# The wait for a full score tile is put on the masked maximum, without a semaphore instruction of its own

## The chip, the cores and the metric

One NeuronCore of a Trainium2 chip runs the whole program. The metric is the device time of one execution in microseconds (us); the engines are PE (TensorE, matmuls), PEld (its weight loads), DVE (VectorE), ACT (ScalarE), POOL (GpSimd) and SP (SyncE, which issues DMAs). DVEq and the like are an engine's instruction sequencer.

## What is computed

Four layers follow one another on 4 batches of 256 tokens with 256 channels, in float32: a decoder layer with masked self-attention and cross-attention (16 heads of 16 each), a latent attention over 512 keys with an int mask (16 heads), a grouped-query attention with an additive mask (32 query heads, 8 key heads), and an RWKV-like layer with a scan. Only the softmax of the four attentions matters here:

```
scores = einsum('bhqd,bhkd->bhqk', q, k) * scale
scores = scores * mask - 10000.0 * (1.0 - mask)      # or + mask, or where(mask, scores, -inf)
probs  = softmax(scores, axis=-1)
ctx    = einsum('bhqk,bhkd->bhqd', probs, v)
```

## The kernel before

Two batches are in work at once (two streams, s = 0 and 1, in two rounds). Each stream has two threads of steps: "main" (projections, exponentials, products, MLPs, the last layer) and "maxima". Every engine runs all steps of all four threads in one fixed order, written out by hand in the table TURNS. So an engine never picks what is ready: it goes through its list and waits at semaphores.

The maxima thread computes the row maxima of the scores ahead of the exponentials. For each tile "A" PE multiplies q and k of one or two heads into a PSUM bank psS (L851; 128 queries by 512 score columns: two heads of 256 keys, or one head of 512 keys in the latent attention) and raises sA_full. DVE waits for sA_full (L1464) and runs one tensor_tensor_reduce per head (L1468): it adds the mask to the scores and takes the maximum of each row. In the profile each of these is a CUSTOM_DVE_ANT_0, called a maximum below, with a DVE_READ_ACCUMULATOR2_ANT that writes the result to rmax. The last of a tile raises sA_max, by which PE gets the bank back. The four psS banks go round through all tiles and through the other matmul outputs of both streams. A part of an attention has 16 tiles (32 in the latent attention); the grouped-query attention has two parts. That makes 96 tiles a batch, 384 in all, and 640 maxima.

After a part's tiles, "m" (L1474 to L1492) turns the maxima into a bfloat16 table, PE transposes it (L860), "M" copies it out of PSUM (L1497), and the main thread's tiles "B" (raw scores on PE L896, mask on DVE L1520 and L1524, maximum taken off on PE L912, exponential on ACT L1189, product on PE L927) use it.

A wait written ahead of an instruction stands on that instruction. The helper alone() (L1331 to L1333) issues a semaphore instruction that raises alone_done, which nobody waits for; where a wait is written ahead of alone(), it stands on this semaphore instruction. alone() is called in stats() ahead of bn_aggr (L1396) and in tile() ahead of the maxima (L1465).

Of the kernel before, what the change touches and what calls it, by code (L numbers as in the profile page):

```python
# [77 lines left out]
def maxima_steps(a):  # L78

    steps = []  # L80
    for p in range(PARTS[a]):
        tiles = [f"A{a}.{p}.{i}" for i in range(TILES[a])]
        if p:
            tiles[AHEAD:AHEAD] = [f"M{a}.{p - 1}", f"F{a}.{p - 1}"]
        steps += tiles + [f"m{a}.{p}"]
    return steps + [f"M{a}.{PARTS[a] - 1}", f"F{a}.{PARTS[a] - 1}"]
# [154 lines left out]
def position(step, kind):  # L241
    return tuple(int(x) for x in step[1:].split(".")) if step[0] == kind and step.count(".") == (kind != "e") + 1 else None
# [69 lines left out]
def build(nc, arg, out):  # L312
# [144 lines left out]
    with ctx:  # L457
# [45 lines left out]
        def bank(*use):  # L503
            return psS[USE[use] % BANKS]
# [814 lines left out]
        def _(dve):  # L1319
# [3 lines left out]
            def link(it, ins):  # L1323

                links[0] += 1
                ins.then_inc(dve_link.sem, 1)
                dve.wait_ge(dve_link.sem, links[0])
# [3 lines left out]
            def alone():  # L1331

                dve.sem_inc(alone_done.sem, 1)  # L1333

            def full(it, z, n):
                dve.wait_ge(lin_full.sem, LIN_N[z.s, it, n] + 1)
                return bank(z.s, it, "lin", n)
# [108 lines left out]
            def maxima(it, z):  # L1446
                lk = lambda ins: link(it, ins)
                for a, (name, h, _, _, keys, mode) in enumerate(ATT):
                    ht = 512 // keys

                    def tile(p, i):
                        qc, hh = divmod(i * ht, HEADS[a])
                        h0 = p * HEADS[a] + hh
                        madd = s_add[:, :] if a == 0 else z.c_add
                        if keys == S:
                            madd = madd[:, qc * S:qc * S + S]
                        if p == 0 and i == 0:
                            if a == 0:
                                dve.wait_ge(sm_ok.sem, 1)
                            if mode == "key":  # L1460
                                dve.wait_ge(z.km_add.sem, z.km_add.at(it, 1))
                            if mode == "add":
                                dve.wait_ge(z.gm_in.sem, z.gm_in.at(it, 2))
                        dve.wait_ge(sA_full.sem, A_TILE[z.s, it, a, p, i] + 1)  # L1464
                        alone()  # L1465
                        for j in range(ht):
                            t = bank(z.s, it, "max", a, p, i)[:, j * keys:j * keys + keys]
                            ins = dve.tensor_tensor_reduce(t, t, madd, 1.0, NEG, ALU.add, ALU.max,  # L1468
                                                           z.rmax[:, qc * 32 + h0 + j:qc * 32 + h0 + j + 1])
                        ins.then_inc(sA_max.sem, 1)  # L1470

                    def negated(p):
                        h0, h1 = p * HEADS[a], (p + 1) * HEADS[a]
                        dve.wait_ge(sA_max.sem, A_DONE[z.s, it, a, p, TILES[a] - 1] + 1)  # L1474
                        rm = z.rmax[:, :].rearrange("p (c h) -> p c h", c=2)[:, :, h0:h1]
                        nm = z.nmax[:, :].rearrange("p (c h) -> p c h", c=2)[:, :, h0:h1]
                        if mode == "mul":

                            rows = s_row if a == 0 else z.c_row
                            for qc in range(C):  # L1480
                                ins = dve.tensor_scalar(rm[:, qc, :], rm[:, qc, :], rows[:, qc:qc + 1],
                                                        rows[:, 2 + qc:3 + qc], ALU.subtract, ALU.mult)
                            lk(ins)
                            for qc in range(C):
                                ins = dve.tensor_scalar(nm[:, qc, :], rm[:, qc, :], rows[:, qc:qc + 1], -1.0,
                                                        ALU.add, ALU.mult)
                            lk(ins)
                        else:
                            lk(dve.tensor_scalar(nm, rm, -1.0, None, ALU.mult))
                        mt = z.mtok[:, :].rearrange("p (c n) -> p c n", c=2)  # L1490
                        lk(dve.tensor_copy(mt[:, :, h0:h1], nm))
                        dve.tensor_tensor(mt[:, :, 32 + h0:32 + h1], nm, mt[:, :, h0:h1], ALU.subtract  # L1492
                                          ).then_inc(z.nm_ok.sem, 1)

                    def turned(p):
                        t = full(it, z, f"{name}_m{p}")
                        dve.tensor_copy(z.mT[p][:, :], t[:, :].bitcast(BF)[:, 0:S]).then_inc(lin_dve.sem, 1)  # L1497

                    for step in maxima_steps(a):
                        if step[0] != "F":  # L1500
                            yield step
                        if step[0] == "A":
                            tile(*position(step, "A")[1:])
                        elif step[0] == "m":
                            negated(int(step.split(".")[1]))
                        elif step[0] == "M":
                            turned(int(step.split(".")[1]))
# [335 lines left out]
```

## Time and profile before

| | us |
|---|---|
| median of 3 runs | 1314.9 |
| lowest, highest run | 1310.66, 1319.76 |
| profiled execution | 1311.57 |
| its span, first to last instruction | 1309.8 |
| DVE busy in it | 851.4 (65%) |
| PE busy in it | 985.1 (75%) |
| TensorE clock granted, mean | 0.837 |

The profile is of one execution. Busy time counts compute instructions; semaphore instructions are not counted, but the chain of work that ended last and the view of one line list them (as DVEq). In the chain, "issue" is time in which the engine waited for nothing that the profile shows.

### The profile page before, as it was taken

The numbers are of one execution on the slowest core, as the hardware profiler recorded it, in microseconds if no ns is written. First come the engines' busy times: TensorE is split into PE (matmuls) and PEld (weight loads), VectorE is DVE, ScalarE is ACT, GpSimd is POOL, SyncE is SP. The second block draws the span as 40 slices with busy tenths as digits, with TensorE's granted clock in tenths as the row PEclk, the third lists the DMA queues.
The fourth block names the chain that finished last, engine by engine and source line by source line (L and its number), as shares of the span: only waits on it lengthen the run. The fifth ranks groups of instructions, "written<-read, shape, count | busy, mean of one in ns | idle before, by whom it ended". The sixth has DMA issues, their size and how long they took to land.

```text
span 1309.8 us, 15659 instructions
## 1 busy us (share of the span) xinstructions
PE 985.1 (75%) x5560; PEld 615.9 (47%) x5560; DVE 851.4 (65%) x2468; ACT 415.8 (32%) x809; POOL 90.8 (7%) x115
## 2 busy tenths in 40 slices
PE   3587667788878577696765776978878886877786
PEld 2244423573457243475552443536714662446664
DVE  3977667429621778788669867772494128878775
ACT  1033113320762177321120330332207622861203
POOL 2001300120001100000020000001100020000000
PEclk9697758996899679898785986868959995897888
DMA  6601720067003500000074006000950042000000
GB/s 218 127 1 65 180 50 1 1 169 178 19 1 70 147 2 2 1 1 1 16 209 98 1 13 137 1 1 5 237 107 18 1 100 53 2 2 1 1 1 16
DMA packets 45117, 73.61 MB, mean 56 GB/s; under 512 B 5920, under 2 KB 36512, under 8 KB 42408
## 3 DMA queue, kind: packets, MB, share of 16 engines
q1 hardware_dynamic: 38752, 48.86, 17.3%
q0 software_dynamic: 6144, 22.29, 5.1%
q10 hardware_dynamic: 144, 1.47, 0.3%
q8 instruction: 44, 0.72, 0.2%
q14 instruction: 33, 0.27, 0.1%
HBM read 58.15 MB, written 14.25 MB: 55 GB/s over the span
## 4 chain that ended last, share of the span: by engine, by line
PE 45%; DVE 29%; issue 9%; ACT 9%; DMA 6%; SPq 1%; POOL 1%; DVEq 0%; POOLq 0%; ACTq 0%
PE psS L800 11%; PE psO L927 7%; DVE psS L1468 5%; PE psB L896 5%; ACT pt L1189 4%; PE psS L807 4%; PE psS L851 3%; PE psS L976 3%; PE psB L909 3%; DVE psB L1520 3%; DVE rmax L1468 2%; DVE stk L1697 2%; DVE psB L1524 2%; PE psS L828 2%; PE psB L912 2%
## 5 line engine op out<-in xcount | busy, mean ns | idle before, releaser
L1189 ACT ACTIVATE pt<-psB 128x512 f32<-128x512 f32 x320 | 185.9, 600 | 352.0 <-PE psB L912 263.3
L1468 DVE CUSTOM_DVE_ANT_0 psS<-psS,pm 128x256 f32<-128x256 f32 (+1 forms) x512 | 232.7, 525 | 42.3 <-PE psS L851 41.5
L851 PE MATMUL psS<-stk 96*128 96x256 bf16 (+1 forms) x640 | 180.7, 396 | 73.7 <-DVE rmax L1468 27.2
L896 PE MATMUL psB<-stk 98*128 98x256 bf16 (+1 forms) x768 | 153.5, 304 | 29.3 <-ACT psB L1201 10.6
L851 PEld LDWEIGHTS psS<-stk 96*128 96x128 bf16 x640 | 61.0, 114 | 179.3 <-DVE rmax L1468 114.9
L800 PE MATMUL psS<-actT,place 128*128 128x256 f32 x448 | 118.8, 420 | 27.9 <-issue 10.2
L927 PE MATMUL psO<-pt,pm 128*32 128x256 f32 x1536 | 114.9, 421 | 20.3 <-ACT oh L1207 15.0
L896 PEld LDWEIGHTS psB<-stk 98*128 98x128 bf16 (+1 forms) x768 | 69.3, 106 | 98.3 <-ACT pt L1189 26.2
L800 PEld LDWEIGHTS psS<-actT,place 128*128 128x128 f32 x448 | 91.8, 211 | 48.7 <-issue 24.0
L1416 DVE TENSOR_TENSOR res<-psS,res 128x512 f32<-128x512 f32 x24 | 16.6, 691 | 144.5 <-PE psS L807 66.1
L703 POOL TENSOR_TENSOR rstd<-veps,mhalf 128x2 f32<-128x2 f32 x28 | 20.0, 715 | 1094.8 <-DVE veps L1400 900.9
L1468 DVE DVE_READ_ACCUMULATOR2_ANT rmax<- 128x1 f32 x640 | 89.1, 139 | 0.0
L912 PE MATMUL psB<-mT,hsel 128*128 128x256 bf16 x256 | 56.8, 309 | 32.0 <-DVE psB L1524 32.0
L927 PEld LDWEIGHTS psO<-pt,pm 128*32 128x32 f32 x1536 | 44.4, 116 | 64.9 <-ACT pt L1189 32.1
L828 PE MATMUL psS<-ident,tok 128*128 128x128 f32 x160 | 29.0, 310 | 45.4 <-DVE tok L1408 38.3
L1520 DVE TENSOR_TENSOR psB<-psB,pm 128x512 f32<-128x512 f32 x64 | 44.4, 698 | 28.5 <-PE psB L896 28.3
L976 PE MATMUL psS<-place,oh 128*128 128x256 f32 x256 | 57.1, 381 | 4.6 <-ACT oh L1215 4.6
L1520 DVE TENSOR_TENSOR psB<-psB,s_mT 128x512 f32<-128x512 f32 x64 | 44.6, 700 | 24.5 <-PE psB L896 24.4
L800 PE MATMUL psS<-pm,place 128*128 128x256 f32 x176 | 46.9, 425 | 12.9 <-DVE stk L1692 8.1
L1348 DVE CAST stk<-oh 128x512 bf16<-128x512 f32 (+2 forms) x32 | 15.4, 482 | 62.3 <-ACT oh L1156 57.3
L912 PEld LDWEIGHTS psB<-mT,hsel 128*128 128x128 bf16 x256 | 22.9, 105 | 67.2 <-DVE psB L1524 48.1
L976 PEld LDWEIGHTS psS<-place,oh 128*128 128x128 f32 x256 | 48.2, 190 | 13.0 <-ACT oh L1215 6.7
(191 smaller groups left out, 1448.6 us busy)
## 6 DMA issues: line engine op xcount, KB each, us to landing
scr_q<-stk SPq DMA_DIRECT2D x16, 384.0 KB, 3.0
stk<-scr_q SPq DMA_DIRECT2D x16, 384.0 KB
stk<-scr_q SPq DMA_DIRECT2D x16, 256.0 KB
place<-in_W_w POOLq DMA_DIRECT2D x4, 1024.0 KB, 7.6
place<-in_W_m POOLq DMA_DIRECT2D x4, 1024.0 KB, 6.5
stk<-scr_q SPq DMA_DIRECT2D x16, 128.0 KB
place<-in_W_w_qkv POOLq DMA_DIRECT2D x2, 768.0 KB, 5.8
scr_k0la<-stk SPq DMA_DIRECT2D x2, 768.0 KB, 6.5
```

Of the source, the lines that this page charges most:

```text
L800: mm = pe.matmul(t, w[:, kc, col:col + m], rhs[:, kc, :], start=(kc == 0), stop=(kc == n - 1))
L807: mm = pe.matmul(t, act[:, kc, tc * P:tc * P + P], w[:, kc, col:col + m], start=(kc == 0), stop=(kc == n - 1))
L828: mm = pe.transpose(t[:, fc * S + tc * P:fc * S + tc * P + P], src[:, tc * H + fc * P:tc * H + fc * P + P], ident[:, :])
L851: mm = pe.matmul(t[:, j * keys:j * keys + keys], qs[0:rows, h0 + j, qc * P:qc * P + P], ks[0:rows, (h0 + j) // per, :], start=True, stop=True)
L896: mm = pe.matmul(t[:, j * S:j * S + S], ks[0:full_rows, hh // per, c * P:c * P + P], qs[0:full_rows, hh, :], start=(j == 0 and mode != "ad ...
L909: pe.matmul(t[:, :], identb[:, :], mp[:, r, c:c + 1, :].broadcast_to([P, 2, S]), start=False, stop=False, skip_group_check=True)
L912: mm = pe.matmul(t[:, j * S:j * S + S], hsel[:, hh:hh + 1].broadcast_to([P, P]), z.mT[p][:, :], start=False, stop=True, skip_group_check=True)
L927: mm = pe.matmul(psO[32 * j:32 * j + 32, 0:S], z.value_columns(a, 2 * s + c, hh // per), src, start=(s == 0 and c == 0), stop=(2 * s + c = ...
L976: mm = pe.matmul(t[:, tc * H:tc * H + H], z.hT[:, f, tc * P:tc * P + P], w2[:, f, :], start=(f == 0), stop=(f == FC - 1))
L1189: act.activation(pt_tile(z, it, a, p, i // 4, i % 4), b_tile(z, it, a, p, i)[:, :], ACT.Exp, bias=bias).then_inc(p_full.sem, 1)
L1468: ins = dve.tensor_tensor_reduce(t, t, madd, 1.0, NEG, ALU.add, ALU.max, z.rmax[:, qc * 32 + h0 + j:qc * 32 + h0 + j + 1])
L1520: ins = dve.tensor_tensor(t, t, m[:, c:c + 1, :].broadcast_to([P, 2, S]), ALU.mult)
```

## The change

In tile() of the maxima thread, the call of alone() between the wait for sA_full and the maxima is taken out. The wait then stands on the first maximum of the tile. stats() keeps its call.

```
                         dve.wait_ge(sA_full.sem, A_TILE[z.s, it, a, p, i] + 1)
-                        alone()
                         for j in range(ht):
                             t = bank(z.s, it, "max", a, p, i)[:, j * keys:j * keys + keys]
                             ins = dve.tensor_tensor_reduce(t, t, madd, 1.0, NEG, ALU.add, ALU.max,
```

## Rows read from the trace of the kernel before

**Rows 1.** Page, part 1: engine, busy us (share of span), instructions.
```profile
PE 985.1 (75%) x5560; PEld 615.9 (47%) x5560; DVE 851.4 (65%) x2468; ACT 415.8 (32%) x809; POOL 90.8 (7%) x115
```

**Rows 2.** Page, part 4: the chain that ended last, by engine and by line.
```profile
PE 45%; DVE 29%; issue 9%; ACT 9%; DMA 6%; SPq 1%; POOL 1%; DVEq 0%; POOLq 0%; ACTq 0%
PE psS L800 11%; PE psO L927 7%; DVE psS L1468 5%; PE psB L896 5%; ACT pt L1189 4%; PE psS L807 4%; PE psS L851 3%; PE psS L976 3%; PE psB L909 3%; DVE psB L1520 3%; DVE rmax L1468 2%; DVE stk L1697 2%; DVE psB L1524 2%; PE psS L828 2%; PE psB L912 2%
```

**Rows 3.** View of lines L1333, L1398: count, duration min/median/max in ns, first and last start.
```profile
L1333 DVEq EVENT_SEMAPHORE  x408: 21/21/5433, 11.2 to 1293.3; - x136
L1398 DVE BATCH_NORM_AGGREGATE mv<-stat x48: 148/166/183, 11.3 to 1293.5; 128x2 f32<-128x6 f32 x48
```

**Rows 4.** View of line L1468: the maxima.
```profile
L1468 DVE CUSTOM_DVE_ANT_0 psS<-psS,pm x512: 417/464/733, 157.3 to 1143.5; 128x256 f32<-128x256 f32 x129, 128x512 f32<-128x512 f32 x42
L1468 DVE CUSTOM_DVE_ANT_0 psS<-psS,s_add x128: 415/463/467, 48.7 to 739.8; 128x256 f32<-128x256 f32 x128
```

**Rows 5.** Timeline, gap-free run: start us, us, engine line op [idle before <-releaser].
```profile
177.84 0.46 DVE L1468 CUSTOM_DVE_ANT_0 psS<-psS,pm 128x256 f32<-128x256 f32 x1
...
178.04 0.61 PE L851 MATMUL psS<-stk 96*128 96x256 bf16 x2 [0.16 <-DVE rmax L1468]
...
178.22 0.46 DVE L1468 CUSTOM_DVE_ANT_0 psS<-psS,pm 128x256 f32<-128x256 f32 x1
...
178.61 0.46 DVE L1468 CUSTOM_DVE_ANT_0 psS<-psS,pm 128x256 f32<-128x256 f32 x1
```

**Rows 6.** Waits of DVE: line waited for, us in total, times, longest us.
```profile
DVE psS L1468 <- PE psS L851: 43.0, 33, 5.7
```

**Rows 7.** Chain in order of time, start us, us: first and last such wake-up of 13.
```profile
174.79 0.62 PE psS L851 x2
175.41 0.03 issue
175.44 0.02 DVEq L1333
175.46 0.13 issue
175.58 0.30 DVE psS L1468
...
1133.82 0.02 DVEq L1333
1133.84 0.13 issue
```

**Rows 8.** Chain in order of time: a mask step that carries its wait itself.
```profile
184.42 0.44 PE psB L896 x2
184.89 0.71 DVE psB L1520
```

**Rows 9.** Timeline of DVE: the same operation at L1608, carrying a wait.
```profile
381.50 0.69 DVE L1416 TENSOR_TENSOR res<-psS,res 128x512 f32<-128x512 f32 x1 [15.49 <-PE psS L807]
382.23 0.42 DVE L1608 CUSTOM_DVE_ANT_0 oh<-res 128x256 f32<-128x256 f32 x1
```

**Rows 10.** Timeline of DVE: two instructions that carry waits, each behind a maximum.
```profile
60.50 0.46 DVE L1468 CUSTOM_DVE_ANT_0 psS<-psS,s_add 128x256 f32<-128x256 f32 x1
...
61.05 0.49 DVE L1481 TENSOR_SCALAR rmax<-rmax,s_row 128x16 f32<-128x16 f32 x2
...
64.27 0.46 DVE L1468 CUSTOM_DVE_ANT_0 psS<-psS,s_add 128x256 f32<-128x256 f32 x1
...
64.65 0.28 DVE L1497 COPY mT<-psS 128x256 bf16<-128x256 bf16 x1
```

**Rows 11.** Chain in order of time, in the run of rows 5.
```profile
177.94 0.28 issue
178.36 0.32 DVE psS L1468
178.71 0.28 issue
```

More of the change, by code:

```diff
@@ L1464, in tile @@
                         dve.wait_ge(sA_full.sem, A_TILE[z.s, it, a, p, i] + 1)
-                        alone()
                         for j in range(ht):
```

## The prediction

> **What bounds the kernel now.** I began with the busy times. PE is busy 75% of the span and DVE 65% [rows 1], so no engine is full, and the time is set by a path that changes engines. The chain that ended last says the same: PE 45%, DVE 29%, and of single lines the maxima take 5% (the operation) and 2% (its accumulator read) [rows 2]. So 7% of 1309.8 us, 92 us, is time in which the end hung on the line that the change touches. The reader should see that this is DVE work, which the change leaves as it is. What it can touch is only what stands between PE's full tile and the start of a maximum.
>
> Then I looked at the timeline for the two situations in which a maximum starts.
>
> In a gap-free run DVE is the slower side. PE waits for a bank and gets it at 178.04, so the maximum at 177.84 is the first of its tile, the one at 178.22 the second, and the one at 178.61 the first of the next tile [rows 5]. The step within a tile, where no semaphore instruction stands, is 178.22 - 177.84 = 0.38 us. The step across the tile boundary, where one stands, is 178.61 - 178.22 = 0.39 us, the same to the rounding. The semaphore instruction is invisible here: DVE's sequencer gets through it while the engine still works.
>
> In the other situation DVE is idle and waits for PE. That happens 33 times and comes to 43.0 us in all [rows 6]. The chain shows what follows when the tile is full: PE's matmuls end at 175.41, then 0.03, the semaphore instruction 0.02, another 0.13, and the maximum starts at 175.58 [rows 7]. That is 0.18 us of wake-up by its pieces. I went through the whole chain in order of time for this pattern: it occurs 13 times, the first at 175.44 and the last at 1133.82 [rows 7].
>
> **The change, part by part.** Removed: L1333 is reached 408 times and bn_aggr 48 times, two for each call of stats() [rows 3], so 408 - 24 = 384 of the calls are those ahead of the tiles. That agrees with the 512 + 128 = 640 maxima [rows 4]: 128 tiles of one (the latent attention's 32 a batch) and 256 of two. All 384 go; 24 stay. Nobody waits for what they raise, so no other wait changes.
>
> Moved: the wait goes from the semaphore instruction to the next instruction of the same engine. Nothing stood between the two, so it passes no other work and no queue; DVE issues no DMA. What is queued behind the wait is what was queued behind it before: the tile's maxima, then the next step of DVE's list. PE waits for them for its bank, and the steps that follow a part wait for its last maximum. The 12 or so first tiles of an attention that also wait for a mask may keep a semaphore instruction for the second wait; that is 12 of 384 and I leave it at nothing.
>
> The gain where DVE waits for PE. A mask step of DVE that carries its own wait shows the price of the new form: PE ends at 184.42 + 0.44 = 184.86 and the mask step starts at 184.89 [rows 8], 0.03 us against 0.18. Each wake-up gets shorter by 0.15 us. On the chain that is 13 x 0.15 = 2.0 us. Bounds: nothing, if every one of the 13 has another wait that ends just as late; and 33 x 0.15 = 5.0 us if all the wake-ups were on the path. I take 2.0, since the chain names the 13.
>
> The gain in gap-free runs: none, by the two equal steps [rows 5]. What hides the semaphore instruction there is the maximum before it, 0.46 us long. If that cover is gone, as after an idle stretch, it is one of the wake-ups above.
>
> The cost of the new form on this very operation. The trace has no tile maximum with a wait, but the same operation with a wait at L1608: the add ends at 381.50 + 0.69 = 382.19, and the operation that waits for it starts at 382.23 [rows 9], 0.04 us. So a wait on this operation wakes it as fast as on the mask step. And a wait that has long been met costs nothing behind a maximum: the copy at L1497 carries one and starts 64.65 - 64.27 = 0.38 us after the maximum [rows 10], as another maximum would. I take zero. The bound on the side of a loss is an instruction whose wait makes it start only when the accumulator has been written: L1481 starts 61.05 - 60.50 = 0.55 us after the last maximum [rows 10], so 0.17 later.
>
> The sum: 1311.57 (the profiled execution) - 2.0 = 1309.6 us. That execution lies 3.3 us below the median of the three runs; against the median it is 1314.9 - 2.0 = 1312.9, and I say 1313.
>
> Where the stalls go: PE gets its bank back 0.15 us sooner after such a wake-up. Each engine keeps its order of work, so an earlier start on one makes no later start on another through the semaphores.
>
> **The rivals.**
>
> A, nothing at all: 1314.9 us. The 13 wake-ups have neighbours that are as late. For it: the chain goes back to PE within a few maxima each time, and a tile started 0.15 sooner only helps if PE then waits for its bank. Against it: the first tiles of a run such as at 175.58 go over into a run in which PE waits for DVE [rows 5], and there 0.15 is 0.15. The Trainium skill has a rule that speaks for A (VectorE: DVE Perf Modes, "The DRAIN you can't avoid"): a semaphore after each of eight copies cost nothing over one semaphore at the end. By that rule alone the sum would be the time before, and the gap-free run agrees with it (0.38 and 0.39 us); the wake-up does not (0.18 against 0.03 us).
>
> B, the other side: a wait on the maximum holds the first one of every tile until the accumulator of the maximum before has been written. Its place is the gap-free run, its price 0.17 us a tile. A tile takes two steps, 0.76 us, so the 92 us of maxima on the chain are some 120 tiles, and 120 x 0.17 = 20 us: 1335. It makes the kernel slower by 1% from 13.1 / 120 = 0.11 us a tile. For it: the sequencer has one instruction to hold where it had a free-standing one. Against it: the copy at L1497, with a wait and behind a maximum, shows none of it [rows 10], and L1481 waits for exactly that accumulator, so its 0.17 is a true dependence.
>
> C, much more: the chain shows 0.28 us of "issue" for a tile in the gap-free run [rows 11], and issue is 9% of the chain, 118 us [rows 2]. If these 0.28 us were the semaphore instruction's doing, 120 tiles x 0.28 = 34 us would go: 1281. Against it: at 177.94 DVE is in the middle of a maximum (177.84 to 178.30) [rows 5], so the issue is the way the chain is drawn through releases that fall together, and no idle time.
>
> D, the change doesn't do what it says: the wait still gets a semaphore instruction of its own when the program is built. Then all stays, 1314.9. Against it: the mask step and L1608 carry theirs.
>
> **How the numbers follow.** A difference of about 1% (13 us) is what a measurement of this kernel can tell from no change. The forecast (gain of up to 5.0 us) has 0.62, A 0.25, B 0.06, C 0.04, D 0.03. Forecast, A and D lie within 1%: 0.62 + 0.25 + 0.03 = 0.90; C is faster by more, 0.04; B is slower by more, 0.06. The range needs to hold only cases within 1%. Below: the whole 5.0 us gained, and runs as far under their median as before (1314.9 - 1310.66 = 4.2): 1314.9 - 5.0 - 4.2 = 1305.7. Above: nothing gained, and runs as far over it as before (4.9): 1319.8. So 1306 to 1319.
>
> **What would show each step right or wrong.** The semaphore instruction at L1333 should be down to 24, or some 36. In the chain, PE L851 should go over to the maximum with about 0.03 us, not 0.18. The step across a tile boundary should stay 0.38; at 0.55 B is right. DVE's wait for L851 should lose about 0.15 us each time, some 5 us of its 43.0, unless PE becomes faster through it. The forecast is wrong if the gap-free step changes, if wake-ups don't shorten, or if PE's granted clock moves by more than the gain.

## The result, and the profile after

The changed kernel took 1305.32 us in the median (16 executions, 1298.74 to 1310.49) beside 1311.63 for the kernel before (16 executions, 1305.81 to 1319.76). The ratio is 0.9947, 95% interval 0.9927 to 0.9967. Measured twice more beside later experiments, it was 0.9995 (0.9967 to 1.0024) and 0.9956 (0.9932 to 0.9980). All 40 executions of the changed kernel have a mean of 1306.6 us (standard error 0.7), the 133 of the kernel before in the four later comparisons (the repeat e0 included) 1311.4 (0.3). So the gain is 4.8 us, 0.9963, with some 1.5 us to either side by the scatter of single executions, which spread over 12 us and more. Taken one by one against their own kernel before, the three means gain 6.9, 1.0 and 5.7 us, with errors of 1.2, 1.6 and 1.2 us: they differ by more than this scatter makes likely, and why is not known. So 1.5 us is the least that the gain is uncertain by.

The forecast was 1313 us, 1306 to 1319, with a gain of 2.0 us. The direction is right. The gain is over twice as large, and the median of the first measurement lies 0.7 us below the range.

The page of the changed kernel, span, busy times and the chain that ended last:

```profile
span 1303.5 us, 15288 instructions
...
PE 981.5 (75%) x5560; PEld 612.6 (47%) x5560; DVE 850.3 (65%) x2468; ACT 415.0 (32%) x809; POOL 90.9 (7%) x115
...
PE 44%; DVE 31%; ACT 10%; DMA 9%; issue 5%; SPq 1%; POOL 1%; DVEq 0%; POOLq 0%; ACTq 0%
PE psS L800 11%; DVE psS L1467 8%; PE psO L927 7%; ACT pt L1189 5%; PE psB L896 4%; PE psS L807 4%; PE psS L976 3%; PE psS L851 3%; DVE psB L1519 3%; PE psB L909 3%; DVE stk L1696 2%; DVE psB L1523 2%; DMA scr_q<-stk 2%; PE psS L828 2%; PE psB L912 1%
```

The work is the same, engine by engine [rows 1]; the maxima are now at L1467. "issue" went from 9% to 5% of the chain [rows 2], over 50 us, while the kernel gained 5. So most of that part of "issue" was no time that could be saved; in the gap-free run it stood beside a working DVE [rows 5, rows 11].

The views of the two lines with semaphore instructions, of the waits of DVE, and of DVE's timeline in the gap-free run that answers to [rows 5]:

```profile
L1333 DVEq EVENT_SEMAPHORE  x24: 21/21/21, 11.6 to 1288.1; - x24
L1464 DVEq EVENT_SEMAPHORE  x14: 21/21/50, 48.4 to 1106.9; - x14
```

```profile
DVE psS L1467 <- PE psS L851: 41.2, 32, 5.5
```

```profile
178.07 0.46 DVE L1467 CUSTOM_DVE_ANT_0 psS<-psS,pm 128x256 f32<-128x256 f32 x1
...
178.46 0.46 DVE L1467 CUSTOM_DVE_ANT_0 psS<-psS,pm 128x256 f32<-128x256 f32 x1
...
178.84 0.46 DVE L1467 CUSTOM_DVE_ANT_0 psS<-psS,pm 128x256 f32<-128x256 f32 x1
```

The 384 are gone [rows 3]; 14 stay at L1464, where a first tile waits for two things (the kernel before has one there). On these 14 the wait for sA_full is still on a semaphore instruction and not on the maximum. The step across the tile boundary is 0.39 us (178.07 to 178.46) and within the tile 0.38, as before. And the wake-up of [rows 7], now in the chain of the changed kernel in order of time:

```profile
174.78 0.62 PE psS L851 x2
175.41 0.02 issue
175.43 0.43 DVE psS L1467
```

From the end of the matmuls at 175.41 to the maximum it is 0.02 us, where it was 0.18. DVE's wait for L851 fell from 43.0 to 41.2 us [rows 6]. Other profiles give 44.6 us for the kernel before (e0) and 44.3 and 43.1 us for the changed kernel (g4, h3), so this total does not tell the two apart.

### The profile page after: what moved, and what is told of

The parts are those of the page before. It is cut to its first block, busy times and chain, and to the rows that moved or that the text cites. A ratio compares the mean times of both kernels' runs of the same rounds, so it can differ in the third digit from the quotient of the medians.

```text
span 1303.5 us, 15288 instructions
## 1 busy us (share of the span) xinstructions
PE 981.5 (75%) x5560; PEld 612.6 (47%) x5560; DVE 850.3 (65%) x2468; ACT 415.0 (32%) x809; POOL 90.9 (7%) x115
## 4 chain that ended last, share of the span: by engine, by line
PE 44%; DVE 31%; ACT 10%; DMA 9%; issue 5%; SPq 1%; POOL 1%; DVEq 0%; POOLq 0%; ACTq 0%
PE psS L800 11%; DVE psS L1467 8%; PE psO L927 7%; ACT pt L1189 5%; PE psB L896 4%; PE psS L807 4%; PE psS L976 3%; PE psS L851 3%; DVE psB L1519 3%; PE psB L909 3%; DVE stk L1696 2%; DVE psB L1523 2%; DMA scr_q<-stk 2%; PE psS L828 2%; PE psB L912 1%
## 5 line engine op out<-in xcount | busy, mean ns | idle before, releaser
L1467 DVE CUSTOM_DVE_ANT_0 psS<-psS,pm 128x256 f32<-128x256 f32 (+1 forms) x512 | 232.5, 525 | 40.7 <-PE psS L851 40.3
L851 PE MATMUL psS<-stk 96*128 96x256 bf16 (+1 forms) x640 | 177.1, 390 | 73.3 <-DVE rmax L1467 26.7
L851 PEld LDWEIGHTS psS<-stk 96*128 96x128 bf16 x640 | 59.9, 112 | 177.1 <-DVE rmax L1467 112.5
L1467 DVE DVE_READ_ACCUMULATOR2_ANT rmax<- 128x1 f32 x640 | 89.1, 139 | 0.0
```

The lines of the kernel that those rows point to most:

```text
L851: mm = pe.matmul(t[:, j * keys:j * keys + keys], qs[0:rows, h0 + j, qc * P:qc * P + P], ks[0:rows, (h0 + j) // per, :], start=True, stop=True)
```

## Experiments

All are compared with the kernel before on the same chip. "Time added" is the mean over the executions less 1306.6 us, the mean of the changed kernel; the error given is the standard error of this difference. "Late starts" are worked out from the trace: for each of the 384 tiles, the start of its first maximum less the later of two moments, the full tile's signal plus 0.02 us and the start that the instruction ahead of it on DVE allows (its end less the overlap seen in gap-free runs). In before's profile 53 starts are late, by 7.3 us in all. 20 of them, with 2.8 us, stand on the chain that ended last; 33, with 4.5 us, don't. In the changed kernel 0.9 us is left, most of it at tiles whose wait stayed on a semaphore instruction.

### The kernel before once more

> The kernel before, run again, for the spans and granted clocks of many executions. Theory W (nearly every late start of a tile's first maximum counts, on or off the chain of one profile): ratio 1.000, and a mean granted clock within 0.002 of the changed kernel's 0.840, so that the clock explains nothing of its gain. Rival K (13 wake-ups on the chain give 2.0 us, the rest of the 6 to 7 us is a higher granted clock of TensorE): a mean clock 0.004 or more below 0.840. Rival I (the instruction itself costs, some 0.018 us for each of 384): says nothing on this run.

Measured: 0.9979 (0.9954 to 1.0005), mean granted clock 0.838. It shows how far apart two measurements of one kernel lie. The mean clock of all executions of before is 0.8375 and of the changed kernel 0.8387, with errors of 0.0004 and 0.0006. The 12 executions of this run alone fix the mean to 0.0014, so they can't tell 0.002 from 0.004. All together differ by 0.0012 (error 0.0007): the 0.004 of rival K does not fit, and a smaller share of the clock is not excluded.

### The instruction kept, the wait moved

```
                         ins.then_inc(sA_max.sem, 1)
+                        alone()          # e1: behind the tile's last maximum
```

> The wait stands on the first maximum, as in the changed kernel, and the semaphore instruction is kept, but behind the tile's last maximum, where no wait stands on it. So the count of 408 semaphore instructions is that of before, and the wake-up is that of after. W and K: ratio 0.995 (some 6.6 us faster than before). I: 1.000, since all 384 instructions are still there.

The view of line L1333 and the chain at a wake-up:

```profile
L1333 DVEq EVENT_SEMAPHORE  x408: 21/21/21, 11.2 to 1288.4; - x136
```

```profile
173.67 0.62 PE psS L851 x2
174.30 0.02 issue
174.32 0.04 DVE psS L1467
```

Measured: 0.9964 (0.9935 to 0.9993). All 408 instructions are there and the gain is there as well (0.6 us, error 1.5, off the changed kernel), so it is not the instruction but where the wait stands.

### Five instead of one

```
                         dve.wait_ge(sA_full.sem, A_TILE[z.s, it, a, p, i] + 1)
+                        for _ in range(5):
+                            alone()
```

> Five semaphore instructions behind the wait instead of one. The wake-up of 0.18 us gets longer by four times the step from one to the next, an estimate of 0.05 us each from the 0.02 us that one takes in the rows and the 0.15 that one adds to a wake-up as bounds: 0.38 us. W: 46 late starts x 0.20 = 9 us slower than before (1.007), or more if further starts become late. K: 13 x 0.20 = 2.6 us slower (1.002). I: 4 x 6.9 = 28 us slower (1.021).

The view of line L1333, and the chain at a wake-up:

```profile
L1333 DVEq EVENT_SEMAPHORE  x1944: 21/21/5981, 11.1 to 1312.5; - x195
```

```profile
177.13 0.62 PE psS L851 x2
177.75 0.03 issue
177.78 0.02 DVEq L1333
177.80 0.08 issue
177.88 0.02 DVEq L1333
...
178.17 0.13 issue
178.30 0.23 DVE psS L1469
```

Measured: 1.0121 (1.0086 to 1.0156), clock 0.830. From one semaphore instruction to the next it is 0.09 us, though each is shown with 0.02, and the wake-up is 0.55 us (177.75 to 178.30). 76 starts are late, by 29.8 us; the time added is 20.8 us (error 2.2), 0.7 us for each us of late start. The estimate of 0.05 us a step was too low by half, so 9 us over the kernel before were expected and some 16 came (0.0121 of 1312). Over the changed kernel, by the measured step, "every late start counts" gives 29 us and "only 13 wake-ups count" 7 us (13 x 0.53), where 20.8 were measured. Neither holds.

### The same five, by groups of tiles

```
+                        if (z.s, it, a, p, i) in ON_CHAIN:    # f1; OFF_CHAIN: f2; not in LATE: f3
+                            for _ in range(5):
+                                alone()
```

> The changed kernel, with five semaphore instructions (which make a wake-up 0.54 us instead of 0.02) only at the 20 tiles whose late start lies on the chain of before's profile: 20 tiles x some 0.5 us = up to 10 us. Theory W (every late start counts, wherever the one chain runs): 10 us above the changed kernel, ratio to before 1.002 or 1.003. Theory P (only the late starts on the chain count): the same 10 us. Both leave the clock as it is.

Measured: 1.0072 (1.0045 to 1.0099), clock 0.832.

> The same five at the other 33 tiles that start late in before's profile, which that chain does not pass. W: 33 x 0.5 = 16 us above the changed kernel, ratio to before 1.007. P: within 2 us of the changed kernel, 0.995 or 0.996. A middle (say 5 us, 0.999) would mean that about a third of them are near enough to the path.

Measured: 0.9983 (0.9964 to 1.0002), clock 0.840.

> The same five at the remaining 331 tiles, where the maximum of before starts straight behind other work of DVE: 1655 semaphore instructions. W and P: all hidden behind the maximum before, as in the gap-free run, so the changed kernel's time (0.995), or up to 3 us over it where a tile of these now comes late. Rival I (each instruction costs some 0.01 to 0.02 us by itself): 1655 x 0.014 = 23 us above, ratio 1.012.

Measured: 0.9993 (0.9976 to 1.0011), clock 0.840.

| tiles | late starts added, us | time added, us | per us |
|---|---|---|---|
| f1: 20 on the chain | 10.1 | 14.3 (error 1.9) | 1.4 |
| f2: 33 late, off the chain | 12.9 | 3.3 (1.3) | 0.3 |
| f3: 331 others | 10.8 | 4.7 (1.2) | 0.4 |
| sum | 33.8 | 22.3 | |
| e2: all | 28.9 | 20.8 (2.2) | 0.7 |

So the chain of one profile does tell where a late start hurts, but not exactly: off the chain a quarter to half of it still comes through. On the chain it costs more than itself. In f3 five instructions, 0.46 us, no longer hide everywhere behind the maxima: close to 50 starts became late there.

How a late start can cost more than itself is seen in f1 at the tile (1, 0, 0, 0, 5), that is stream 1, round 0, attention 0, part 0, tile 5. TensorE's timeline and granted clock by stretches, of the changed kernel:

```profile
77.39 0.38 PE L896 MATMUL psB<-stk 96*128 96x256 bf16 x2
79.44 0.82 PE L909 MATMUL psB<-s_parts,identb 128*128 128x512 bf16 x3 [1.67 <-DVE psB L1519]
80.10 0.38 PE L912 MATMUL psB<-mT,hsel 128*128 128x256 bf16 x2
```

```profile
78.00:80.00 2.00, 0.56 (x3) 1.00 0.00 0
80.00:82.00 2.00, 2.00 (x17) 1.00 0.00 0
82.00:84.00 2.00, 2.00 (x26) 1.00 0.03 8
```

and of f1 (the columns of the stretches are from:to, length, PE busy with its matmuls, granted clock, DMA share, GB/s):

```profile
78.54 0.38 PE L905 MATMUL psB<-stk 96*128 96x256 bf16 x2
81.19 1.46 PE L918 MATMUL psB<-s_parts,identb 128*128 128x512 bf16 x3 [2.27 <-DVE psB L1531]
82.45 0.63 PE L921 MATMUL psB<-mT,hsel 128*128 128x256 bf16 x2
```

```profile
78.00:80.00 2.00, 0.92 (x8) 1.00 0.01 4
80.00:82.00 2.00, 0.81 (x2) 0.74 0.00 0
82.00:84.00 2.00, 2.00 (x10) 0.50 0.00 0
```

The maximum holds DVE up, the mask step behind it comes later, and TensorE waits 2.27 us instead of 1.67. Behind this wait its clock is granted at 0.50, the 1.2 GHz level, and the three mask matmuls take 1.46 us instead of 0.82. Set side by side instruction by instruction, f1 loses 0.53 us at this maximum and another 1.5 us by the next mask steps. The Trainium skill tells of the like (TensorE: Matmul & The Clock Gate, "HAM oscillation"): in a kernel whose matmuls wait for DMAs, the matmuls behind each wait start at the half rate. Here the wait is one for VectorE, and the rows show the same fall, 1.00 to 0.50.

The kernel before, with one semaphore instruction at this tile, has no such fall there. Its timeline and stretches:

```profile
80.54 0.82 PE L909 MATMUL psB<-s_parts,identb 128*128 128x512 bf16 x3 [1.82 <-DVE psB L1520]
```

```profile
80.00:82.00 2.00, 1.46 (x11) 1.00 0.00 0
82.00:84.00 2.00, 2.00 (x15) 1.00 0.00 0
```

It waits 1.82 us and goes on at 1.00, and set side by side with the changed kernel it loses 0.15 us at this maximum and nothing more behind it. So at this tile one semaphore instruction costs its 0.15 us and five cost some 2 us: the loss does not grow in proportion.

### Is it the clock? First tiles against tiles inside a part

```
+                        if (z.s, it, a, p, i) in HELD:    # h1: the 9 first tiles; h2: the 11 others of ON_CHAIN
+                            for _ in range(10):
+                                alone()
```

> The changed kernel with ten semaphore instructions at the 9 tiles of before's chain that are the first of their part. By the step of 0.092 us that five of them showed, each starts 1.0 us later. TensorE's granted clock is at its low level there in the changed kernel (0.50 in eight of the nine stretches), so a longer wait can take nothing from it. Theory Q (a late start costs more than itself only where the clock falls in the longer wait) and theory P (it costs itself): 9 x 1.0 = 9 us above the changed kernel, or less where a part's start is hidden. Rival R (each late start on the path costs 1.4 times itself, for whatever reason): 13 us.

Measured: 1.0016 (0.9992 to 1.0040), clock 0.838. Late starts 8.9 us, time added 7.5 us (error 1.5): 0.8 per us.

> The same ten at the 11 other tiles of that chain, which lie inside a part, between products and exponentials, where the clock is mostly at its high level. Q: well over 11 x 1.0 us, some 18 to 25 us above the changed kernel, with a mean granted clock lower by 0.005 or more and the low level in the profile right behind some of these tiles. P: 11 us, the clock as it was. R: 15 us.

Measured: 1.0078 (1.0050 to 1.0107), clock 0.834. Late starts 10.8 us, time added 14.8 us (error 1.9; 6 executions): 1.4 per us.

A stretch behind such a tile, of h1 and of h2:

```profile
178.00:180.00 2.00, 1.43 (x7) 0.50 0.00 0
```

```profile
80.00:82.00 2.00, 0.68 (x2) 0.87 0.00 0
82.00:84.00 2.00, 2.00 (x10) 0.50 0.00 0
84.00:86.00 2.00, 2.00 (x12) 0.77 0.00 0
```

Where the clock is low anyhow, a late start costs itself or less. Where it is high and can fall, it costs more (by 2 errors), and the mean clock goes down by 0.005. R's 13 us for h1 is 3.7 errors off, its 15 us for h2 fits. Q's 18 to 25 us for h2 is too much; the surplus is some 4 us for 11 tiles and not the double. The fall of the clock is seen at the place above, in f1 and in h2, and fits both groups. That it is the whole of the surplus is not shown: a kernel in which the clock can't fall was not tried.

### One instruction back, by groups

The edits of f1 to f3 with one alone() instead of five.

> The changed kernel with one semaphore instruction back, at the 20 tiles only that start late on before's chain. Theory Q (a late start on the path costs its delay and, where TensorE's wait then ends at the low clock, as much as half of it again; five instructions cost 15.9 us at 20 tiles for 10 us of delay): 2.8 us of late starts x 1.5 = 4 us above the changed kernel, ratio to before 0.998. Theory P (only the delay itself): 2.8 us, 0.997. Theory W (all late starts count alike): 2.8 of 7, 0.997.

Measured: 0.9983 (0.9958 to 1.0008).

> One semaphore instruction back at the other 33 late tiles. Q: 4.5 us of late starts x 0.3 (what five of them showed: 4.9 us for 16) = 1.4 us above the changed kernel, 0.996. P: nothing, 0.995. W: 4.5 us, 0.9985.

Measured: 0.9962 (0.9939 to 0.9985).

> One semaphore instruction back at the remaining 331 tiles, none of which started late in before. Q, P and W: the changed kernel's time, 0.995; with five, 53 of them came late, with one they should not. Rival I (the instruction itself): 331 of 384 of the gain lost, 0.999 or 1.000.

Measured: 0.9966 (0.9938 to 0.9994).

> The changed kernel itself beside the three, on the same chip: 0.995, as measured at first (0.9947), and a mean granted clock near 0.840.

Measured: 0.9995 (0.9967 to 1.0024).

g1 to g3 come out near what Q had, the 331 hidden instructions costing nothing to speak of. But the changed kernel itself was the slowest of the four, which no theory has; with intervals of 3 to 4 us to either side the four together order nothing. Against the 1306.6 us of all its executions, g1 to g3 add 0.5, -1.5 and -1.4 us (errors 1.2 to 1.7). So at the dose of the change itself no group's share of the gain is shown. What is known of the groups comes from the fivefold and tenfold doses above.

> The changed kernel a third time, since the first two measurements, 0.9947 and 0.9995, hardly overlap: with them it gives the size of the gain. If the gain is what the three groups of tiles sum up to (some 5 us), 0.996; if it is the 2.0 us of the prediction, 0.9985.

Measured: 0.9956 (0.9932 to 0.9980). With the three measurements together, 0.9963.

### Two other places

```
-                alone()          # e3: in stats(), ahead of bn_aggr
```

> The changed kernel with the other call of alone(), ahead of bn_aggr, taken out too: 24 more semaphore instructions gone. There DVE waits for its own bn_stats; the step from its end to bn_aggr should shorten from 0.15 to about 0.04 us. W (every late start counts): 24 x 0.11 = 2.6 us below the changed kernel, ratio 0.993 to before. K: half of it, as only one stream's norm is on the chain at a time, 0.994, not to be told from W here. I: 24 x 0.018 = 0.4 us, 0.9945.

DVE's timeline at a layer norm, of the changed kernel and of e3:

```profile
140.27 0.75 DVE L1394 BATCH_NORM_STATS2 stat<-res 128x6 f32<-128x256 f32 x2
141.17 0.25 DVE L1398 BATCH_NORM_AGGREGATE mv<-stat 128x2 f32<-128x6 f32 x2
```

```profile
138.75 0.75 DVE L1394 BATCH_NORM_STATS2 stat<-res 128x6 f32<-128x256 f32 x2
139.54 0.25 DVE L1397 BATCH_NORM_AGGREGATE mv<-stat 128x2 f32<-128x6 f32 x2
```

The step from bn_stats to bn_aggr shrinks from 0.15 to 0.04 us, as expected. Measured: 0.9941 (0.9916 to 0.9965), 1.1 us (error 1.5) below the changed kernel. Its ratio is the lowest of all; that it beats the changed kernel is not shown.

```
                             dve.wait_ge(sB_raw.sem, B_RAW[z.s, it, a, p, i] + 1)
+                            alone()          # f4: ahead of the mask step
```

> The changed kernel, with the semaphore instruction put at another place, between the wait for the raw scores and the mask step (128 times; in 53 of them DVE is idle and waits for TensorE in the changed kernel's profile, and 21 of those wake-ups are on its chain). Each wake-up gets 0.15 us longer. W: 53 x 0.15 = 8 us above the changed kernel, ratio to before 1.001. P: 21 x 0.15 = 3 us, 0.997.

The chain at such a wake-up:

```profile
184.49 0.44 PE psB L896 x2
184.93 0.03 issue
184.96 0.02 DVEq L1333
184.98 0.09 issue
185.07 0.71 DVE psB L1520
```

From the end of the matmuls to the mask step it is 0.14 us, against 0.03 without the semaphore instruction [rows 8]. So the price at this place is 0.11 us a wake-up and not the 0.15 that was expected; ahead of bn_aggr it is the same 0.11. With 0.11, W gives 5.8 us and P 2.3. Measured: 0.9964 (0.9944 to 0.9985), 0.9 us (error 1.4) above the changed kernel. W is out by over 3 errors; P and nothing are both possible. So 53 wake-ups, each 0.11 us later, can cost next to nothing.

## Why the prediction was right or wrong

- **What goes**: right. 24 semaphore instructions are left at L1333, and 14 at L1464, 13 of them new, where the forecast left "12 or so".
- **Gap-free runs gain nothing**: right. The step across the boundary stayed 0.39 us, and 331 instructions put back (g3, 0.9966) leave the changed kernel's time.
- **The wake-up**: right in size, 0.18 to 0.02 us (0.03 forecast). The Trainium skill's picture of it (Perfetto Trace Analysis, "Sequencer-only Instruction" and "DVE / Act Engine Instruction") is that an engine's instruction waits decoded in a wait queue, while behind a sequencer's own instruction the next one is still to be fetched and decoded; the 0.02 and 0.18 us agree in kind. The Trainium skill's eight copies that took no longer with a semaphore after each (VectorE: DVE Perf Modes, "The DRAIN you can't avoid") agree with the step of 0.39 us, where DVE was at work. Where it woke up, a semaphore instruction that carried the wait cost 0.15 us.
- **"13 x 0.15 = 2.0 us"**: this term failed; 4.8 us were measured, and 6.3 in the first comparison. The mechanism was right and the size off. The runs name three reasons. The 13 were the full wake-ups on the chain; with those late by less it has 20 late starts, 2.8 us. Of these, the ones inside a part cost 1.4 times themselves (h2) and the first ones 0.8 (h1): 1.7 x 1.4 + 1.1 x 0.8 = 3.3 us. And the 33 off the chain, 4.5 us, were taken as nothing and count a quarter (f2): 1.2 us. That is 4.5 us; since 0.9 of the 7.3 us of late starts is still there in the changed kernel, some 4 us, within the error of 4.8. This sum takes the factors of 0.5 and 1 us of delay as good for 0.15 us, which no run shows: at the tile of f1 the kernel before lost its 0.15 us once and kept the clock. So it is shown that the term was too small: e1, e3, f4 and g3, which keep the wait on the maximum at the late tiles, gain 5.1, 6.8, 4.6 and 5.2 us (errors 1.3 to 1.7) over their own kernel before. That late starts off the chain count is shown at five times the dose. How the 4.8 us divide stays open. The lower bound was safe. The upper, 33 x 0.15 = 5.0, bounds this well only by luck, as it knows nothing of the clock.
- **The start of the sum**: the second miss. The forecast took 1314.9 us, the median of three runs, for the time before, though the profiled execution lay 3.3 us under it. Over 16 executions the median is 1311.63. From the execution that the sum was made against it gave 1309.6. This choice is 3.3 of the 7.7 us by which 1313 was off; the same range laid around 1309.6 would have held the time. That the profiled execution lay so near the median is luck.
- **DVE's wait falls by some 5 us**: not borne out. In the two profiles compared it is 1.8 us less, and profiles of one and the same kernel differ by 1.6 us (43.0 and 44.6) and 3.1 us (41.2, 44.3 and 43.1).
- **The rivals**: A (nothing) is out by the three measurements together and by e1 (0.9964), though one of the three alone (0.9995) would have allowed it. B is out by the step of 0.39 us and C by the chain, which lost over 50 us of "issue" for 5 us of time. D is out by the count.

## What to carry to other kernels

Let a wait stand on the instruction that needs it: a separate semaphore instruction was free here while its engine was at work and made each wake-up longer, by 0.15 us ahead of a maximum and 0.11 ahead of a mask step. When pricing wake-ups, the chain of one profile gives the order of magnitude and not the sum, since delays off the chain came through by a quarter and a longer wait of TensorE can bring its clock down. And with single executions that spread over 12 us, a median of three lay further off (3.3 us) than the gain that was forecast: more executions of the kernel before are worth having ahead of the sum.

## What was not expected of the hardware

A semaphore instruction of DVE is shown with 0.02 us, but five in a row stand 0.09 us apart. What it adds to a wake-up depends on the instruction behind it: 0.15 us ahead of a maximum, 0.11 ahead of a mask step or bn_aggr. At one tile a delay of 0.5 us on DVE made TensorE's next stretch run at the low clock and cost 1.5 us more. The mean granted clock moved from 0.839 to 0.832 with 20 such delays, and not at all with 33 others (0.840).
